# Loads in order of use, and twelve heads packed into 192 columns, in an f32 transformer chain

### What is the reference?

```python
def tok(x):                       # stage A
    h = relu(w_pw @ depthwise_conv7(x.T) + b_pw)       # per batch row, 192 channels
    h = max_pool2(h)                                   # 256 -> 128 positions
    return layernorm(real(fft2(h))) * gamma + beta
def attn(Z):                      # stage B, one head
    Q, K, V = Z @ Wq.T + bq, Z @ Wk.T + bk, Z @ Wv.T + bv
    return softmax(Q @ K.T / sqrt(192)) @ V
def ffn(x):                       # stage C, then D
    h = ln(x) * ln1_g + ln1_b
    q, k, v = split(h @ in_w.T + in_b, 3)              # 12 heads of 16 columns each
    attn = softmax(q_h @ k_h.T / sqrt(16))             # per head, 128 x 128
    x = x + concat(attn @ v_h) @ out_w.T + out_b       # end of stage C
    x = x + gelu(x @ mlp_w1 + mlp_b1) @ mlp_w2 + mlp_b2
    return x + top2_of_4_experts(ln(x))                # hidden width 768
h = tok(x)
h = h + attn(ln(h))
h = h + ffn(ln(h))
h = h + wkv_attention(ln(h))                           # stage E
h = h + ternary_gated_ffn(ln(h))                       # stage F
```

### Which lines change?

Stage A: the pointwise weights are loaded ahead of the bulk of x and have a semaphore of their own, as have the two DFT matrices; GpSimd no longer waits for the whole set and no longer makes the bf16 copy of the identity there (it does so at the start of stage D). The load of WD2 (2880 KB) is issued during stage A, before the end of that stage is waited for, and not behind it. The padded query and key weights are loaded to spare tiles in stage A, too. In the second and third step of stage B GpSimd packs them to 192 columns each; SyncE issues the other weights of stage C, waits for the packing, and then issues six small loads of the biases, all between the load of weight piece 1 and that of piece 2. In stage C queries and keys come from three column blocks together; two heads share 32 rows, the keys are written twice, each with the other head's rows multiplied by zero, and biases ride on a row of ones. The division by the row sums goes from one VectorE operation of 128x1536 to three GpSimd operations of 128x512.

```diff
-        Cm = dict(wq=sb("wqC", [128, 2, 384]), wk=sb("wkC", [128, 2, 384]), wv=sb("wvC", [128, 2, C]),
-                  wo=sb("woC", [128, 3, C]), **normed_rows("C", 6))
+        Cm = dict(wqk=sb("wqkC", [128, 2, 384]), wv=sb("wvC", [128, 2, C]), wo=sb("woC", [128, 2, C]),
+                  odd=sb("odd", [128, 2]), **normed_rows("C", 6))
...
+        def head_row(h):
+
+            return 32 * (h // 2 % 4), h // 8
+
+        def head_place(h):
+
+            return h // 2 % 4, h % 2 + 2 * (h // 8)
+
+        def head_index(h):
+            j, g = head_place(h)
+            return (0, 4, 8, 10)[j] + g
...
+        staged = [x.rearrange("p (k c) -> p k c", k=2) for x in
+                  (e1E[:, 0:4 * C], Em["K"][:, :, :].rearrange("p b t -> p (b t)")[:, 0:4 * C])]
...
+            sp.dma_start(A["wpw"][:, 0, 0:C], d["wpw"][:, 0, :]).then_inc(s["in_pw"], 16)
+            for p in range(2):
+                r = slice(64 * p, 64 * p + 64)
+                sp.dma_start(A["wpw"][r, 1 + p, 0:C], d["wpw"][r, 1, :]).then_inc(s["in_pw"], 16)
             load(A["x0"][:, 2:8], "x0b", "in_x")
             load(A["x1"][:, 2:8], "x1b", "in_x")
-            sp.dma_start(A["wpw"][:, 0, 0:C], d["wpw"][:, 0, :]).then_inc(s["in_A"], 16)
-            for p in range(2):
-                r = slice(64 * p, 64 * p + 64)
-                sp.dma_start(A["wpw"][r, 1 + p, 0:C], d["wpw"][r, 1, :]).then_inc(s["in_A"], 16)
-            load(A["fd"][:, :, :], "fd", "in_A")
-            load(A["fs"][:, :, :], "fs", "in_A")
+            load(A["fd"][:, :, :], "fd", "in_dft")
+            load(A["fs"][:, :, :], "fs", "in_dft")
             load(rows[:, :], "rows", "in_A")
             load(ident[:, :], "ident", "in_A")
...
+            w_ffn = d["w_ffn"].rearrange("p (f n) -> p f n", f=NF)
+            sp.dma_start(WD2[:, :, :], w_ffn[:, :, 2 * HID:WEACH]).then_inc(s["in_D"], 16)
...
+            for k, n in enumerate(("wqC", "wkC")):
+                sp.dma_start(staged[k], d[n]).then_inc(s["in_qk"], 16)
+
+            def head_weights():
+
+                sp.dma_start(Cm["wv"][:, 0, :], d["wvC"][:, 0, :]).then_inc(s["in_C"], 16)
+                for r in (slice(0, 64), slice(65, 128)):
+                    sp.dma_start(Cm["wv"][r, 1, :], d["wvC"][r, 1, :]).then_inc(s["in_C"], 16)
+                sp.dma_start(Cm["wv"][64:65, 1, :], d["rows"][0:1, ROW["in_bv"][0]:ROW["in_bv"][1]]).then_inc(s["in_C"], 16)
+                for g in range(3):
+                    sp.dma_start(Cm["wo"][64 * (g % 2):64 * (g % 2) + 64, g // 2, :],
+                                 d["woC"].rearrange("(j x) g n -> g j x n", x=32)[g, :, 0:HD, :]).then_inc(s["in_C"], 16)
+                sp.wait_ge(s["qk_packed"], 3)
+                for first, at in ((QB, (0, 64, 128)), (KB, (256, 320, 192))):
+                    bias = d["cols"].rearrange("(j x) n -> n j x", x=32)[first:first + 3, :, 0:HD]
+                    for g in range(3):
+                        sp.dma_start(Cm["wqk"][64:65, 1, at[g]:at[g] + 64].rearrange("p (h x) -> p h x", x=HD),
+                                     bias[g:g + 1], allow_slow_non_contiguous=True).then_inc(s["in_C"], 16)
...
             ended(1)
-            w_ffn = d["w_ffn"].rearrange("p (f n) -> p f n", f=NF)
-            sp.dma_start(WD2[:, :, :], w_ffn[:, :, 2 * HID:WEACH]).then_inc(s["in_D"], 16)
 
             def load_piece(u):
 
                 after(sp, "w_lo", u, back=2)
                 sp.dma_start(raw[u.slot][:, :, :], w_ffn[:, :, bass.ts(u.v, PIECE)]).then_inc(s[f"in_w{u.slot}"], 16)
 
-            pipelined(sp, B, 2, 2, [(load_piece, 0)])
-            for n in ("wq", "wk", "wv", "wo"):
-                load(Cm[n][:, :, :], n + "C", "in_C")
+            pipelined(sp, B, 2, 2, [(load_piece, 0), (only(1, head_weights), 0)])
...
             def a_dft_c(u):
+                if u.lo == 0:
+                    pe.wait_ge(s["in_dft"], 16 * 2)
                 for p in range(2):
...
-            pe.wait_ge(s["in_A"], 16 * 7)
+            pe.wait_ge(s["in_pw"], 16 * 3)
...
-            def c_queries(u):
+            def c_queries_keys(u):
                 z = c["zT"][u.slot]
                 after(pe, "c_zT", u)
-                for g in range(3):
-                    o, k = PS[:, 6, g * T:(g + 1) * T], slice(g * 128, (g + 1) * 128)
-                    mm(o, c["wq"][:, 0, k], z[:, 0, :], True, False)
-                    last = mm(o, c["wq"][:, 1, k], z[:, 1, :], False, True)
-                last.then_inc(s["c_q_made"], 1)
-
-            def c_keys(u):
-                z = c["zT"][u.slot]
-                after(pe, "c_zT", u)
-                after(pe, "c_k", u, back=1)
+                after(pe, "c_q", u, back=1)
+                after(pe, "c_k", u, back=1, per=2)
                 after(pe, "c_cT", u, back=3)
-                for g in range(3):
-                    o, k = PS[:, 7, g * T:(g + 1) * T], slice(g * 128, (g + 1) * 128)
-                    mm(o, c["wk"][:, 0, k], z[:, 0, :], True, False)
-                    last = mm(o, c["wk"][:, 1, k], z[:, 1, :], False, True)
-                last.then_inc(s["c_k_made"], 1)
+                for m in range(3):
+                    o, k = PS[:, 7, m * T:(m + 1) * T], slice(m * 128, (m + 1) * 128)
+                    mm(o, c["wqk"][:, 0, k], z[:, 0, :], True, False)
+                    last = mm(o, c["wqk"][:, 1, k], z[:, 1, :], False, True)
+                last.then_inc(s["c_qk_made"], 1)
...
             def c_scores(u):
                 after(pe, "c_q", u)
-                after(pe, "c_k", u)
+                after(pe, "c_k", u, per=2)
                 after(pe, "c_exp", u, back=1)
-                for g in range(3):
-                    for j in range(4):
-                        last = mm(PS[:, j, g * T:(g + 1) * T], c["qT"][u.slot][32 * j:32 * j + HD, g, :],
-                                  c["kT"][u.slot][32 * j:32 * j + HD, g, :], True, True)
+                for h in (0, 2, 4, 6, 1, 3, 5, 7, 8, 10, 9, 11):
+                    (r, k), (j, g) = head_row(h), head_place(h)
+                    last = mm(PS[:, j, g * T:(g + 1) * T], c["qT"][u.slot][r:r + 32, k, :],
+                              c["kT"][u.slot][r:r + 32, 2 * k + h % 2, :], True, True)
                 last.then_inc(s["c_scored"], 1)
...
             def c_turn_p01(u):
-                after(pe, "c_scaled", u)
+                after(pe, "c_scaled", u, per=3, k=1)
                 after(pe, "c_pT2", u, back=1)
                 turn_weights(u, 0)
                 after(pe, "c_v", u)
+                after(pe, "c_scaled", u, per=3, k=2)
                 turn_weights(u, 1)
 
             def c_turn_p2(u):
                 after(pe, "c_pT", u, per=2, k=1)
+                after(pe, "c_scaled", u, per=3)
                 turn_weights(u, 2)
...
-                for h in range(HEADS):
-                    j, g = h % 4, h // 4
-
-                    last = mm(PS[32 * j:32 * j + 32, 7, g * T:(g + 1) * T], c["v"][u.slot][:, h, :],
-                              c["PT"][:, j * 3 + g, :], True, True)
+                    after(pe, "c_q", later(u, 2))
+                    after(pe, "c_k", later(u, 2), per=2)
+                for h in (0, 2, 4, 6, 1, 3, 5, 7, 8, 10, 9, 11):
+                    r, k = head_row(h)
+
+                    last = mm(PS[r:r + 32, 7, k * T:(k + 1) * T], c["v"][u.slot][:, h // 2, 2 * (h % 2):2 * (h % 2) + 2, :],
+                              c["PT"][:, head_index(h), :], h % 2 == 0, h % 2 == 1)
...
-                for g in range(3):
-                    last = mm(PS[:, 6, 0:C], t[:, g, :], c["wo"][:, g, :], g == 0, g == 2)
-                last.then_inc(s["c_projected"], 1)
-
-            pe.wait_ge(s["in_C"], 64)
+                    after(pe, "c_zT", later(u, 3))
+                mm(PS[:, 6, 0:C], t[:, 0, :], c["wo"][:, 0, :], True, False)
+                mm(PS[:, 6, 0:C], t[0:C1, 1, :], c["wo"][0:C1, 1, :], False, True).then_inc(s["c_projected"], 1)
+
+            pe.wait_ge(s["in_C"], 16 * 13)
+            pe.wait_ge(s["qk_packed"], 3)
             pe.wait_ge(s["padded"], 17)
-            pipelined(pe, B, 2, 3, [(c_scores, 2), (from_second(c_turn), 1), (c_turn_p01, 3), (c_queries, 1), (c_turn_p2, 3),
-                                    (c_keys, 1), (c_values, 2), (c_project, 4), (c_attend, 3)])
+            pe.wait_ge(s["c_zeros"], 6)
+            pipelined(pe, B, 2, 3, [(c_scores, 2), (from_second(c_turn), 1), (c_turn_p01, 3), (c_queries_keys, 1),
+                                    (c_turn_p2, 3), (c_values, 2), (c_project, 4), (c_attend, 3)])
...
-                    for g in range(3):
-                        h = 3 * j + g
+                for j, n in enumerate((4, 4, 2, 2)):
+                    for g in range(n):
+                        h = (0, 4, 8, 10)[j] + g
                         last = act.activation(c["E"][i][:, h, :], PS[:, j, g * T:(g + 1) * T], ACT.Exp,
...
+            dve.wait_ge(s["padded"], 17)
+            for k in range(2):
```

(112 more changed lines are left out.)

### What did one profiled run look like?

The page is one execution under the profiler, slowest core; times in us unless marked ns, Lnnn a source line. Parts: engine busy times, 40 slices in busy tenths (PEclk is TensorE's granted clock), DMA queues, the critical chain, the costliest instruction groups (busy, mean ns, idle before and its releaser), DMA issues. The chain is left out here.

```text
span 768.5 us, 13871 instructions
## 1 busy us (share of the span) xinstructions
PE 666.2 (87%) x4502; PEld 576.2 (75%) x4502; DVE 504.5 (66%) x1225; ACT 398.8 (52%) x1084; POOL 215.1 (28%) x394
## 2 busy tenths in 40 slices
PE   0898839988888889789999999999999999999554
PEld 0666638977777778669999889889888998998432
DVE  6499626656877777513334634367587768989996
ACT  2355216646776767633334332362576267557644
POOL 0278734434455444124432001000100011110111
PEclk9999969998999999999999999999999999999965
DMA  8000051230001000012000000000000000000001
GB/s 311 0 1 1 1 173 33 38 93 14 15 15 21 13 10 9 1 31 87 1 1 2 0 1 1 1 1 0 2 1 1 1 1 22 1 1 2 21 0 42
DMA packets 29879, 18.65 MB, mean 24 GB/s; under 512 B 23424, under 2 KB 27776, under 8 KB 29440
## 3 DMA queue, kind: packets, MB, share of 16 engines
q1 hardware_dynamic: 29824, 17.95, 8.1%
HBM read 16.37 MB, written 1.57 MB: 23 GB/s over the span
## 5 line engine op out<-in xcount | busy, mean ns | idle before, releaser
L527 PE MATMUL PS<-WD,G 128*128 128x192 f32 x960 | 164.4, 327 | 0.0
L527 PE MATMUL PS<-X,WU 128*128 128x512 f32 (+1 forms) x720 | 155.6, 368 | 4.2 <-DMA wg<-in_wg 2.9
L527 PEld LDWEIGHTS PS<-WD,G 128*128 128x128 f32 x960 | 155.8, 190 | 1.0
L1064 ACT ACTIVATE G<-PS,cols 128x512 f32<-128x512 f32 (+1 forms) x144 | 88.1, 616 | 124.2 <-PE PS L527 122.6
L527 PEld LDWEIGHTS PS<-X,WU 128*128 128x128 f32 x720 | 121.3, 190 | 28.7 <-ACT G L1064 3.6
L1035 ACT ACTIVATE E<-PS,nmC 128x128 f32<-128x128 f32 x192 | 66.9, 382 | 1.2 <-DVE nmC L1443 1.1
L1919 POOL TENSOR_TENSOR WU<-raw,WU 128x240 f32 (+1 forms) x32 | 37.0, 1157 | 86.8 <-ACT WU L943 86.8
L527 PE MATMUL PS<-cv,wpw 128*128 128x256 f32 x128 | 31.9, 406 | 20.7 <-POOL cv L1955 20.7
L1244 DVE SCALAR_TENSOR_TENSOR cv<-x,cols,cv 128x512 f32<-128x512 f32 x80 | 45.6, 642 | 4.8 <-ACT cv L953 4.8
L1244 DVE SCALAR_TENSOR_TENSOR H<-PS,comb,H 128x192 f32<-128x192 f32 x64 | 24.0, 410 | 37.6 <-PE PS L527 37.5
L527 PEld LDWEIGHTS PS<-cv,wpw 128*128 128x128 f32 x128 | 26.3, 206 | 26.5 <-issue 21.0
(11 more groups left out here) (259 smaller groups left out, 1388.6 us busy)
## 6 DMA issues: line engine op xcount, KB each, us to landing
raw<-in_w_ffn SPq DMA_DIRECT2D x32, 120.0 KB, 2.6
WD<-in_w_ffn SPq DMA_DIRECT2D x1, 2880.0 KB, 10.1
x<-in_x0b SPq DMA_DIRECT2D x1, 1572.0 KB, 8.2
rows<-in_rows SPq DMA_DIRECT2D x1, 1314.0 KB, 10.5
out<-H SPq DMA_DIRECT2D x3, 384.0 KB, 2.6
MIX<-in_w_in SPq DMA_DIRECT2D x1, 1024.0 KB, 5.0
x<-in_x1b SPq DMA_DIRECT2D x1, 786.0 KB, 10.1
x<-in_x0a SPq DMA_DIRECT2D x1, 524.0 KB, 3.3
```

The lines of the kernel that those rows point to most:

```text
L527: return nc.tensor.matmul(o, l, r, start=start, stop=stop, **kw)
L1064: act.activation(q["G"][:, m, 0:size * T], up_bank(m)[:, 0:size * T], ACT.Gelu, bias=cols[:, HB + w * HCH + m:HB + w * HCH + m + 1]).then_ ...
```

### How long did it take before?

| what | value |
|---|---|
| profiled execution, its own time | 771.03 us |
| its span | 768.5 us |
| PE, DVE, ACT, POOL busy | 666.2, 504.5, 398.8, 215.1 us |
| stage A starts computing on TensorE | 20.75 us |
| stage B starts (first ScalarE copy) | 100.15 us |
| query matmuls of stage C (L527, zTC, wqC) | x192, 29.4 us |
| key matmuls of stage C (L527, zTC, wkC) | x192, 24.5 us |
| projection matmuls of stage C (woC, cTC), one unit | x6, 1.14 us |
| transposes of four heads (L675), one unit | 0.60 us |
| ScalarE copies of four transposed heads (L1044) | x32, mean 580 ns |
| VectorE row maxima (L1437) | x16, mean 1748 ns |
| load of WD (2880 KB), issue to landing | 10.1 us |
| load of one piece `raw` (120 KB), median | 2.6 us |

### What was predicted before the run?

The prediction took chains of waits, not a busy engine, to bound the kernel at three places. Stages A, B and C give 6.5 + 2.5 + 6, so 15 us off 770.75: 756 us, range 747 to 767.

### Did it help?

The edit saved 2.4% of the run time.

The changed kernel takes 751.86 us (749.70 to 755.32, four executions) against 771.04 us beside it, a ratio of 0.9762 with a 95% interval of [0.9729, 0.9796]: about 19 us faster, a little more than the 15 us forecast. Its profiled execution, the second fastest of the four (750.02 us), has a span of 747.7 us, 20.8 us under that of the kernel before.

What follows compares the result with a forecast made beforehand.

Steps and rivals of the forecast that it cites:

- forecast as 6 us net: Stage C: 0.45 us saved a unit, 7 us over 16 units, less 1 us at the stage's start.
- new zeros and sums: Start of stage C: extra work expected to cost 1 us, taken off the 7 us gain over 16 units.
- the new chain: Stage C: without VectorE's 2.12 us division, the chain runs over GpSimd, transposes and copy, 8.8 us a unit.
- 4.95 + 2 x 1.26 + 0.6 + 0.55 + 0.2 = 8.8 us a unit: Stage C unit: 4.95 to the division, two GpSimd thirds at 1.26, transposes 0.6, copy 0.55, latency 0.2.
- 0.45 was forecast: Stage C: saving per unit, from 9.25 us before to 8.8 us; 7 us over 16 units.
- TensorE's saving: Stage C: fewer query and key matmuls, about 1.6 us a unit, and 0.4 of the projection, claimed off the chain.
- forecast as 6.5 us: Start of stage A: TensorE and the whole stage behind it move forward by 6.5 us.
- the add starts at about 12.1 and TensorE moves forward by 6.5 us: Start of stage A: with its own semaphores GpSimd's last-tap add starts near 12.1, not 18.66, moving TensorE forward 6.5 us.
- forecast as 2.5 us: Start of stage B: 7.5 us gained on the first weight piece, about 5 coming back, counted as 2.5 us.
- The 7.5 us gain: Start of stage B: without WD ahead, the first weight piece lands in about 2.6 us, where ScalarE idled 10.21 us.
- what came back: Stage B: about 5 us lost, as piece 2 is issued after packing (some 2 us) and six issues of about 0.6.
- The feared slowdown: Stage C: VectorE stretches each GpSimd third to 2.15 us, chain 10.6 us a unit, kernel about 783; chance of slower 0.04.

### Why the size was right and the places were not

**The main cause of the 19 us** is the division of stage C by the row sums, moved from VectorE to GpSimd. Before, VectorE did the 1.76 to 2.12 us division of a unit's 128x1536 exponentials and then its 1.75 us row maxima of the next unit, and ScalarE could start the next exponentials only behind the maxima. With the division on GpSimd the maxima run beside it. The kernel before with this one move alone took 752.9 us (ratio 0.977), against 751.9 us for the whole change (0.976); the whole change with the division put back on VectorE took 768.7 us (0.998). Both of these kernels also have GpSimd's share of the weight split one step later, as the changed kernel has; as the second of them is back at the old time, that shift is not the cause. Moving the division and cutting it into three parts, which let TensorE start on the first part early, were tried only together.

**Stage C was forecast as 6 us net and gave 16.8** (17.3 from the first to the last exponential, 0.5 lost ahead of it, where 1 us was forecast for new zeros and sums). The mechanism and the new chain were right: to the division, over two of its thirds on GpSimd, through transposes and a copy, to the next exponentials. The step that failed is the sum "4.95 + 2 x 1.26 + 0.6 + 0.55 + 0.2 = 8.8 us a unit"; a unit takes 8.00 us. GpSimd's third was priced at 1.26 us, from an addition of two full tiles of 128x512; the multiplication by one broadcast factor a head takes 1.04 us on average, 0.4 less over two thirds. The stretch from the first exponential to the division is 4.73 us and not 4.95, as VectorE is now done with its normalization early and the reciprocal waits for ScalarE alone. Transposes, copy and latencies came to 1.2 us and not 1.35. Over the stage a unit went from 9.21 to 8.06 us (the first two of the changed kernel take 8.70 and 8.22), 1.15 us less where 0.45 was forecast, and this makes some 10 of the 10.8 us that were missing.

**TensorE's saving was said to lie off the chain, and it does.** Half of the query and key instructions went. With the division on either engine, packing shortened the stage by only 1.1 to 1.6 us. The surprise was how much TensorE could still hold: unpacked, beside a division on GpSimd, its 7.8 us of work just fit into a unit of 8.16 us.

**Stage A, with the weights loaded first and GpSimd no longer waiting for the whole set, was forecast as 6.5 us and gave 4.0, of which TensorE's earlier start accounts for 1.4.** The step "the add starts at about 12.1 and TensorE moves forward by 6.5 us" was half right: GpSimd's addition started at 11.92 us, but was held until VectorE's ten operations for the second unit had run out at 17.43 us (6.75 + 10.68), so it took 6.63 us and TensorE started at 19.38 and not at about 14.3 (20.75 less 6.5). With VectorE made to wait for that addition, it took 1.34 us and TensorE started at 14.22. The Trainium skill, SBUF — State Buffer, section SBUF: two separate sides, says that a VectorE operation with two inputs in SBUF and a GpSimd operation that reads SBUF exclude each other through a shared pair of ports. By that rule the trace agrees, with 6.63 against 1.34 us; here GpSimd also did not get in between VectorE's back-to-back operations, as its addition ended 1.1 us behind the last of them. The prediction had seen this effect in stage C (2.15 us for 240 elements) and named it as the way to a slower kernel there, but did not apply it to stage A. The other 2.6 us come from TensorE's speed in the two profiled executions. 1.7 us is its clock: the first eight matmul instructions with a DFT matrix took 2.82 us at a granted clock of 1.00, and 4.54 us in the kernel before, at 0.75 and 0.83. The sixteen instructions ahead of them took 5.60 and not 6.55 us with a granted clock of 1.00 in both, a difference whose cause stays open. The change does not fix this speed: another kernel with the same stage A took 6.52 and 4.51 us for them and started stage B 2.4 us later. So these 2.6 us are luck of the execution.

**Stage B, no longer behind the 2880 KB load, was forecast as 2.5 us and gave 0.4.** The 7.5 us gain came (8.1: ScalarE's wait for the first piece fell from 10.21 to 2.13 us). The term that was mis-sized is what came back, put at 5 us (some 2 for the packing on GpSimd and six issues of 0.6) and measured at 7.7. The load of the third piece was issued 8.7 us later for it: the six issues took 3.9 us, and the wait for the packing 4.8. Its copies take 1.1 us, but GpSimd came to them late, behind its share in splitting the second weight piece. ScalarE idled 4.74 us for the third piece and did its cast 9.34 us behind the second; with the six bias loads moved behind the weight pieces it came 3.39 us behind it, 6.0 us sooner. The rest lies in two stretches before and behind the stall, where TensorE took 2.7 us for a unit's twelve query and key matmul instructions and not 1.5, with a granted clock of 0.50 (100 to 104 us) and 0.93 and 0.65 (112 to 120 us). With the wait and the six loads moved stage B took 61.2 us and not 68.7, and the kernel 744.9 us (ratio 0.965).

**The feared slowdown did not come.** It needed VectorE to stretch each third of the division to 2.15 us, as it had stretched GpSimd's part of the weight split. But the VectorE operation that had stretched GpSimd in stage C was the division itself, whose tile and factors both lie in SBUF: beside it, even a GpSimd operation on 128x1 took 1.72 us in the kernel before, and 0.22 us elsewhere. Once it had moved, what runs beside GpSimd reads PSUM (the row maxima, 1.82 us), and three thirds took 3.03 us.

Over- and underestimates cancelled in part: 4.6 us too much for A and B, 10.8 too little for C, so that 15 us were forecast where the two spans differ by 20.8. That the total came out this near is partly luck. What is not resolved is the small sum of packing and loads without the division: the kernel with the division on VectorE was 0.2% faster than the kernel before, with an interval from 0.02% to 0.42%, so by up to about 3 us.

### What carries over to other kernels?

Where one engine does two jobs between two runs of another, the job that the second run does not need can go to an idle engine even if that takes twice as long there (3.03 against 1.76 us here). Here its consumers took it in parts; without the parts it was not tried. Before pricing GpSimd work, ask what VectorE does in the same microseconds: in these traces operations on two SBUF tiles shut it out for a whole run of them, and reads from PSUM did not. And when a load is taken out of a queue, look at what is put in: here six tiny loads, placed between two weight pieces behind a wait for another engine, cost about as much as a 2880 KB load had (7.5 against 8.1 us), and more than half of that was the wait. What the wait cost here was set by when the other engine got to its work (4.8 us), more than by how long the work was (1.1 us).

### What did the hardware show beyond the forecast?

- GpSimd took 1.04 us for a 128x512 multiplication by a broadcast factor, 1.26 us for an addition of two full tiles of the same size, both undisturbed.
- A GpSimd operation held off by VectorE stayed so over several back-to-back VectorE operations, 6.63 us in all, not only over the one that was running.
- The same eight matmul instructions of stage A took 2.82 us with a granted clock of 1.00 between 28 and 32 us, and 4.51 us with 0.57. The sixteen ahead of them took 5.60 and 6.52 us with a granted clock of 1.00 in both.
- Between stage C's first zTC copy and its first exponential, 7.6 us passed with a granted clock of 1.00 (from 160 to 178 us, in the kernel before with only the division moved), 9.6 us with 0.81 (the changed kernel) and 11.0 us with 0.65 (the changed kernel with the division back on VectorE); in the kernel before it was 9.1 us with 0.91. It is no strict order: with the six bias loads moved behind the weight pieces it was 9.6 us with 0.73.
